# Two narrow attentions run as one pipeline of sixteen sequences, with row maxima moved into spare contraction rows

## The diff under test

The two calls become one call, one block and one unrolled schedule of 16 items (8 self, then 8 cross). A step handles a pair of heads. `step(n, at)` says what else is placed in step `at` of item `n`: the end of item `n - 1`, the preparation and first scores of item `n + 1`, the transposes of item `n + 2`. The weights of the cross attention are loaded into the same buffers during the last self items. A head fills 48 contraction rows in place of 64; for the second scores two further rows hold ones on the key side and the high and low part of the negative maximum on the query side, which DMAs put there. In the self attention the masks are products in bfloat16 for both kinds of scores, and the blocks above the diagonal are left out. One exponential and one maximum serve a pair of heads. The value products keep their order of two heads a step; their sums share one bank, and heads are copied out in groups of four. The projections, transposes and rotations keep their form, apart from the width of the low part and three PSUM banks in place of two.

```diff
-        self.bank = [ctx.enter_context(nc.psum_tensor(f"bank{i}", [P, 512], FP32)) for i in range(8)]
+        self.banks = [ctx.enter_context(nc.psum_tensor(f"bank{i}", [P, 2, 512], FP32)) for i in range(4)]
+        self.bank = [self.banks[i // 2][:, i % 2, :] for i in range(8)]
...
+class PrepOrder:
+    BANKS = 3
+    def __init__(self, uses):
+        self.bank, self.ready, self.engine, self.nth, self.free = {}, {}, {}, {}, {}
+        done, last = {"act": 0, "dve": 0}, []
+        for i, (name, item) in enumerate(uses):
+            e = "dve" if name in ("k0", "k1", "q0", "q1", "h0", "h1", "h2", "h3", "out0", "out1") else "act"
+            done[e] += 1
+            self.bank[name, item], self.ready[name, item] = i % self.BANKS, i + 1
+            self.engine[name, item], self.nth[name, item] = e, done[e]
+            self.free[name, item] = last[i - self.BANKS] if i >= self.BANKS else None
+            last.append((e, done[e]))
...
+def attention_narrow(nc, chip, rotary, self_weights, cross_weights, ctx_dram, bias_dram):
+    ITEMS = 2 * BATCH
+    PAIRS = NH // 2
     SCALE = 0.25
-    PTS = 4
+    ROWS = 3 * HW
+    SLOT_PAIRS = 3
+    VP = HW + 2
...
+    def step(n, at):
+        f = n - 1 if n >= 1 else None
+        g = n + 1 if n + 1 < ITEMS else None
+        e = n + 2 if n + 2 < ITEMS else None
+        a, b = [], []
+        if f is not None:
+            a += {0: ["h0", "h2"], 1: ["h1", "h3"]}.get(at, [])
+            b += {3: ["hT0", "hT1"] if cross(f) else [], 8: ["out0"], 9: ["out1"]}.get(at, [])
+        a, b = [(x, f) for x in a], [(x, f) for x in b]
+        if at == 2:
+            a.append(("negB", n))
+        if g is not None:
+            whole = [x for x in ("kT02", "kT03", "kT12", "kT13") if cross(g)]
+            a += [(x, g) for x in {3: ["kT01"] + whole[0:1], 4: ["q0"] + whole[1:2], 5: ["kT11"] + whole[2:3],
+                                   6: ["qT00", "qT01"], 7: ["qT03", "qT10"], 10: ["qT12"], 11: ["v0"], 12: ["qT13"],
+                                   13: ["negA"]}.get(at, [])]
+            b += [(x, g) for x in {0: ["k0"], 1: ["k1"], 2: ["kT00"], 4: ["kT10"], 5: whole[3:4] + ["q1"], 6: ["qT02"],
+                                   7: ["qT11"], 12: ["v1"]}.get(at, [])]
+            if at >= 8:
+                a.insert(0, (2 * (at - 8), g))
+                b.insert(0, (2 * (at - 8) + 1, g))
+        if e is not None:
+            a += [(x, e) for x in {14: ["xT0"]}.get(at, [])]
+            b += [(x, e) for x in {14: ["xT1"], 15: ["ctxT"] if cross(e) else []}.get(at, [])]
+        return a, b
+    order = lambda n, names: [(x, n) for x in names]
+    before = (order(0, ["xT0", "xT1", "k0", "k1", "v0", "v1", "kT00", "kT01", "q0", "kT10", "kT11", "q1"]
+                    + [f"qT{t}{i}" for i in range(4) for t in range(TILES)] + list(range(PAIRS)) + ["negA"])
+              + order(1, ["xT0", "xT1"]))
+    after = order(ITEMS - 1, ["h0", "h2", "h1", "h3", "hT0", "hT1", "out0", "out1"])
+    whole = before + [u for n in range(ITEMS) for at in range(PAIRS) for slot in step(n, at) for u in slot] + after
+    uses = PrepOrder([u for u in whole if isinstance(u[0], str)])
...
+    score, scoreT = chip.banks[0], chip.banks[1]
+    prep, hbank = [chip.bank[4], chip.bank[5], chip.bank[6]], chip.bank[7]
...
+    half = lambda h, rows: slice(64 * (h % 2), 64 * (h % 2) + rows)
+    masked = lambda bank: bank.rearrange("p (a b) -> p a b", b=SEQ)[:, :, 0:P]
...
+            for n in range(ITEMS):
+                for i, name in enumerate(("negA", "negB")):
+                    sp.wait_ge(s["prep_act"], uses.nth[name, n])
+                    for r in range(2):
+                        for l in range(2):
+                            row, at = 64 * r + ROWS + l, 16 * l + 8 * r
+                            sp.dma_start(qT[row:row + 1, n % 2, 8 * i:8 * i + 8, :].bitcast(FP32), negT[at:at + 8, i, :].bitcast(FP32))\
+                              .then_inc(s[f"{name}_there"], 16)
...
-            def second_pair(h, batch, par):
...
-                    for hh in (h, h + 1):
-                        last = pe.matmul(scoreT[hh % 2][:, cols], select[half(hh), hh:hh + 1].to_broadcast([64, P]),
-                                         negT[half(hh), par, :], start=False, stop=cross, skip_group_check=True)
...
+            def first_scores(n, pair):
+                if pair % 4 == 0:
+                    read(f"qT0{pair // 4}", n)
+                    read(f"qT1{pair // 4}", n)
+                pe.wait_ge(s["scores_read"], n * PAIRS + pair)
                 for t in range(TILES):
+                    for h in (2 * pair, 2 * pair + 1):
+                        q = qT[half(h, ROWS), n % 2, pair, t * P:(t + 1) * P]
+                        if cross(n):
+                            out, keys = score[:, h % 2, t * SEQ:(t + 1) * SEQ], SEQ
+                        else:
+                            out, keys = score[:, h % 2, t * P:t * P + (t + 1) * P], (t + 1) * P
+                        last = pe.matmul(out, q, kT[half(h, ROWS), n % 2, key_block(n, h), 0:keys],
+                                         start=(t == 0), stop=cross(n), skip_group_check=True)
+                        if cross(n) and t == TILES - 1:
                             last.then_inc(s["scores_ready"], 1)
+                if not cross(n):
+                    for h in range(2):
+                        pe.matmul(masked(score[:, h, :]), ident16[:, :], own16[:, :].unsqueeze(1).to_broadcast([P, 2, P]),
+                                  start=False, stop=True, skip_group_check=True).then_inc(s["scores_ready"], 1)
+            def second_scores(n, pair):
+                if pair % 8 == 0:
+                    pe.wait_ge(s["negA_there" if pair == 0 else "negB_there"], 64 * (n + 1))
+                pe.wait_ge(s["exp_ready"], n * PAIRS + pair)
                 for k in range(TILES):
+                    for h in (2 * pair, 2 * pair + 1):
+                        keys = kT[half(h, ROWS + 2), n % 2, key_block(n, h), k * P:(k + 1) * P]
+                        q0 = 0 if cross(n) else k * P
+                        last = pe.matmul(scoreT[:, h % 2, k * SEQ:(k + 1) * SEQ - q0], keys,
+                                         qT[half(h, ROWS + 2), n % 2, pair, q0:SEQ],
+                                         start=(k == 0), stop=cross(n), skip_group_check=True)
+                        if cross(n) and k == TILES - 1:
                             last.then_inc(s["scoresT_ready"], 1)
+                if not cross(n):
+                    for h in range(2):
+                        pe.matmul(masked(scoreT[:, h, :]), ident16[:, :], hide16[:, :].unsqueeze(1).to_broadcast([P, 2, P]),
+                                  start=False, stop=True, skip_group_check=True).then_inc(s["scoresT_ready"], 1)
...
+            for n in range(ITEMS):
+                for at in range(PAIRS):
+                    second_scores(n, at)
+                    early, late = step(n, at)
+                    for name, item in early:
+                        emit(name, item)
+                    if at == 0 and n >= 1:
+                        values(n - 1, PAIRS - 1)
+                    elif at >= 1:
+                        values(n, at - 1)
+                    for name, item in late:
+                        emit(name, item)
+            values(ITEMS - 1, PAIRS - 1)
...
+            def exponentials(n, pair):
+                act.wait_ge(s["scoresT_ready"], 2 * (n * PAIRS + pair + 1))
+                turn_ = n * PAIRS + pair
+                if turn_ >= SLOT_PAIRS:
+                    act.wait_ge(s["values_ready"], 2 * (turn_ - SLOT_PAIRS + 1))
+                cols = 2 * SEQ if cross(n) else SEQ + P
+                act.activation(probsT[:, turn_ % SLOT_PAIRS, :, 0:cols], scoreT[:, :, 0:cols], ACT.Exp, scale=SCALE)\
+                   .then_inc(s["exp_ready"], 1)
...
-                    dve.memset(tick[:, :], 0.0)
-                    for t in range(TILES):
-                        nk = (t + 1) * P
-                        at_ = C_OWN if t == 0 else C_CAUSAL
-                        dve.tensor_tensor_reduce(out=scratch2[t][:, 0:nk], in0=b[:, t * SEQ:t * SEQ + nk],
-                                                 in1=chip.const[:, at_:at_ + nk], scale=1.0, scalar=FLOOR,
-                                                 op0=ALU.add, op1=ALU.max, accum_out=mx[:, t, h:h + 1])
-                    dve.drain().then_inc(s["scores_read"], 1)
...
+            def maxima(n, pair):
+                dve.wait_ge(s["scores_ready"], 2 * (n * PAIRS + pair + 1))
+                at = pair // 8 * 16 + pair % 8
+                if cross(n):
+                    seen, to = score[:, :, :].rearrange("p h (t k) -> p h t k", t=TILES), mx[:, 0:TILES, at:at + 9:8]
+                else:
+                    seen, to = score[:, :, 0:3 * P].rearrange("p h (t k) -> p h t k", t=3), mx[:, :, at:at + 9:8]
```

(178 more changed lines are left out.)

475 lines of the change are left out of this document (164 added, 311 removed).

## The program it belongs to

```python
# self attention
q, k = _apply_rope(q), _apply_rope(k)
k, v = jnp.repeat(k, GROUP, axis=1), jnp.repeat(v, GROUP, axis=1)
scores = jnp.einsum('bhqd,bhkd->bhqk', q, k)
scores = jnp.where(causal, -jnp.inf, scores)
attn = jax.nn.softmax(scores / jnp.sqrt(jnp.float32(HD)), axis=-1)
ctx = jnp.einsum('bhqk,bhkd->bhqd', attn, v)
ctx = jnp.swapaxes(ctx, -2, -1).reshape(b, t, D)
return ctx @ Wo
# cross attention
q, k = apply_axial_rope(q, pos_map), apply_axial_rope(k, ctx_pos_map)
w = jax.nn.softmax(jnp.einsum('bqhd,bkhd->bhqk', q, k) * scale, axis=-1)
return jnp.einsum('bhqk,bkhd->bqhd', w, v).reshape(b, n, -1) @ Wout + bout
# around each of them
x = _layernorm(x + sublayer(x))
```

## Baseline

| what | value |
|---|---|
| time, median of 3 runs | 4351.02 us (4342.74 to 4356.64) |
| the profiled execution's own time | 4323.99 us |
| its span | 4322.0 us |
| TensorE matmuls busy, whole span | 3714.3 us (86%) |
| VectorE busy | 1918.8 us (44%) |
| ScalarE busy | 1308.8 us (30%) |
| first to last exponential, self attention | starts at 2110.6 and 2782.1 us |
| first to last exponential, cross attention | starts at 2891.1 and 3591.5 us |

### One profiled run, no edit

The page is one execution under the profiler, slowest core; times in us unless marked ns, Lnnn a source line. Parts: engine busy times, 40 slices in busy tenths (PEclk is TensorE's granted clock), DMA queues, the critical chain, the costliest instruction groups (busy, mean ns, idle before and its releaser), DMA issues. The chain is left out here.

```text
span 4322.0 us, 60181 instructions
## 1 busy us (share of the span) xinstructions
PE 3714.3 (86%) x20058; PEld 2564.1 (59%) x20059; DVE 1918.8 (44%) x6611; ACT 1308.8 (30%) x2941; POOL 279.3 (6%) x304
## 2 busy tenths in 40 slices
PE   7899999899999998894688887768777886799996
PEld 7667777677777776542455554434444443577775
DVE  4334433344443443214454545545555555543435
ACT  1233322333333333411232333224333344221121
POOL 2231000030000000413000000000000000000000
PEclk8999999999999999897788999879999998899998
DMA  6511111131111111444000000010000001100001
GB/s 222 176 41 53 44 39 39 48 135 42 44 41 41 46 44 68 151 136 127 1 1 2 2 1 1 1 39 3 4 3 6 4 1 40 30 10 19 10 19 39
DMA packets 83735, 191.45 MB, mean 44 GB/s; under 512 B 22416, under 2 KB 27792, under 8 KB 82456
## 3 DMA queue, kind: packets, MB, share of 16 engines
q0 software_dynamic: 31360, 94.52, 7.1%
q1 hardware_dynamic: 52192, 94.53, 6.3%
HBM read 138.56 MB, written 50.47 MB: 44 GB/s over the span
## 5 line engine op out<-in xcount | busy, mean ns | idle before, releaser
L1696 ACT ACTIVATE probsT_c<-bank 128x512 f32<-128x512 f32 x256 | 147.5, 596 | 369.6 <-PE bank L1559 369.6
L1786 DVE TENSOR_REDUCE mx_y<-bank 128x2 f32<-128x512 f32 x288 | 185.9, 688 | 153.2 <-PE bank L1534 151.9
L1696 ACT ACTIVATE probsT_y<-bank 128x512 f32<-128x512 f32 x256 | 147.7, 596 | 312.6 <-PE bank L1552 310.0
L446 PE MATMUL bank<-wo_s,work_s 128*128 128x512 f32 x512 | 228.9, 598 | 7.1 <-ACT work_s L478 3.8
L446 PE MATMUL bank<-wo_x,work_x 128*128 128x512 f32 x512 | 227.2, 594 | 5.1 <-ACT work_x L478 3.8
L478 ACT ACTIVATE work_s<-bank 128x512 f32<-128x512 f32 (+1 forms) x224 | 104.2, 465 | 355.7 <-PE bank L435 174.4
L478 ACT ACTIVATE work_x<-bank 128x256 f32<-128x256 f32 (+1 forms) x240 | 109.6, 460 | 322.9 <-PE bank L435 188.6
L583 DVE CUSTOM_DVE_ANT_0 work_x<-bank,work_x 128x256 f32<-128x256 f32 x256 | 97.8, 420 | 221.0 <-issue 221.0
L524 ACT ACTIVATE work_x<-work_x 128x256 f32<-128x256 f32 x256 | 128.3, 502 | 195.9 <-DVE work_x L588 195.9
L583 DVE CUSTOM_DVE_ANT_0 work_s<-bank,const 128x128 f32<-128x128 f32 (+1 forms) x256 | 80.8, 353 | 214.3 <-issue 214.3
L1534 PE MATMUL bank<-kT_c,qT_c 64*128 64x256 f32 x576 | 91.2, 403 | 97.3 <-DVEq L1797 96.3
(11 more groups left out here) (416 smaller groups left out, 8195.4 us busy)
## 6 DMA issues: line engine op xcount, KB each, us to landing
wq_lo_s<-wq_lo_s POOLq DMA_DIRECT2D x64, 512.0 KB, 3.6
wq_lo_x<-wq_lo_x POOLq DMA_DIRECT2D x64, 512.0 KB, 3.5
expert_rows<-table_zero SPq DMA_DIRECT2D x20, 512.0 KB, 14.1
work_m<-expert_rows SPq DMA_DIRECT2D x40, 256.0 KB, 2.6
expert_products<-work_m POOLq DMA_DIRECT2D x40, 256.0 KB, 2.7
expert_table<-table_zero SPq DMA_DIRECT2D x16, 512.0 KB, 13.7
weights_m<-expert_table SPq DMA_DIRECT2D x4, 2048.0 KB, 9.8
ug_rows<-in_L_ffn_W_gate SPq DMA_DIRECT2D x9, 512.0 KB, 3.9
```

Source lines behind the costliest of these rows:

```text
L446: last = pe.matmul(out[t][:, :], oT[:, h, t * P:(t + 1) * P], wo[:, h, :], start=(h == 0), stop=(h == H - 1), skip_group_check=True)
L1696: act.activation(probsT[:, h % PTS, :], scoreT[h % 2][:, :], ACT.Exp, scale=SCALE)\
L1786: dve.tensor_reduce(mx[:, :, h], b[:, :].rearrange("p (t k) -> p t k", t=TILES), AX.X, ALU.max)\
```

## Measured

Run time went down by 9.5%.

The changed kernel takes 3937.8 us (median of 4 runs, 3936.41 to 3943.48) against 4352.95 us: a ratio of 0.9052, interval 0.9034 to 0.907, or 415 us less. The profiled execution of the kernel after took 3938.37 us (span 3936.7), that of the kernel before 4323.99 us, 27 us under its own median of 4351.02 us. So the two traces differ by 385.3 us.

The account below looks back on a forecast made before the run. TensorE, working through a fixed order, was taken to set the pace in both attentions. Gains of 93 + 35 + 104 + 72 - 8 = 296 us took 4351 to about 4055; predicted 4060 us, likely 3970 to 4160.

Parts of the forecast that it names:

- Faster by far more than its noise: Whole kernel: 0.93 chance of faster, 0.02 within 0.3%, 0.05 slower; predicted 4060 us, likely between 3970 and 4160.
- 93 us between the attentions: Of 108.4 us between last self and first cross exponential, all but some 15 us of finishing work goes.
- 35 us for the last sequence: The last cross item prepares nothing, so its 90 us shrink to about 55 with the finish.
- 13 us for each self and 9 us for each cross sequence: Steady rounds: fewer products, shorter waits for self maxima, output and norm hidden; 104 and 72 us in all.
- Half of the busy time of the products with maxima: Products subtracting maxima, busy 54.0 and 47.6 us in 500, overlap others; removing them saves about 4 us a sequence.
- 8 us for a longer start: At the start of the joined attentions, a longer start costs about 8 us, subtracted from the gains.
- The slower way, every pair waiting for VectorE: First scores packed into eight of sixteen steps: items take 100 us or more, about 4400 us; chance of slower 0.05.

## Looking back

### Why the prediction was right in direction and too small in size

The main cause of the gain of 415 us is that TensorE no longer waits for other engines at the end of a sequence, at its start and between the attentions. From the end of the stage ahead to the last norm the two traces differ by 403 us, of which TensorE's busy time is 176 us (1244.6 to 1068.6 us); the other 227 us are idle time of TensorE, gone. In steady stretches the waits that were not for maxima were 5.4 us a self and 7.9 us a cross sequence, about 98 us in all, and none of them is left; waits for maxima are about 66 us shorter, and the rest lies between the attentions and in the last sequence. With nothing changed but each sequence finished before the next one, the changed kernel loses 140 of the 415 us, the largest loss of any single edit, though it does the same work. With the attentions merely set apart it loses 37 us, and with one unused sequence prepared at the end 48 us. In the self attention TensorE is now busy 95% of the time, and its granted clock rose from a mean of 0.86 to 0.89 to 1.00.

- **Faster by far more than its noise:** this held. The forecast was 296 us less with a range down to 3970 us; 3937.8 us lies below it.
- **93 us between the attentions:** the trace shows 92.1 us gone. The reason was partly another: with the attentions merely set apart again the kernel lost only 37 us, since a last self sequence without preparation ends 35.7 us sooner. The rest fits the unused self sequence that the kernel before prepared and the set-up of its second call: in a kernel that has the attentions apart but neither of these (and three more parts of the change undone), the last self sequence and the stretch behind it took 54 us less than in the kernel before. No run put the unused self sequence back alone.
- **35 us for the last sequence:** this was too small. From the negation of the last of its maxima to the last norm, the last sequence takes 55.6 us, as counted, but it had taken 106.0 us before, and not 90, as its finish came on top of the preparation. That is 50 us less, and with one unused sequence prepared again the kernel lost 48 us.
- **13 us for each self and 9 us for each cross sequence:** this step failed, and it is the largest part of the error. The periods fell by 19.1 us (86.1 to 67.0) and 15.4 us (89.8 to 74.4). Three things lie behind it. First, waits that were not for maxima, 5.4 us a self and 7.9 us a cross sequence, vanished altogether; I had counted only a few us for hiding the output and the norm. With each sequence finished before the next one again, a cross sequence took 83.5 us. Second, the wait for maxima fell as forecast in the self attention (9.3 to 3.3 us) and somewhat in the cross attention (8.6 to 6.1 us). Third, TensorE's busy time fell by 8 to 9 us a self and about 5 us a cross sequence, where I had counted 4. In the self attention the granted clock rose from a mean of 0.86 to 0.89 to 1.00, and no term of the sum stood for that. With the self maxima alone taken as before, in two masked passes per head on VectorE, the clock went back to 0.85 to 0.87, and a self sequence grew by 8.0 us, of which only 4.5 us were waiting. In the cross attention the clock did not rise, and no run divides the 5 us.
- **Half of the busy time of the products with maxima:** these products do cost less than their rows say, but half was still too much. With products of the same form put back in their place, on zeros, the kernel took 38 us longer, 2.5 us a self and 1.5 us a cross sequence in place of 4.
- **8 us for a longer start:** from the end of the stage ahead to the first exponential it took 74.2 us before and 75.5 us after; the cost is 1 us.
- **The slower way, every pair waiting for VectorE:** it did not come. A pair's maximum takes 1.23 us in the cross attention, and TensorE, which has other products to do meanwhile, waits only 6.1 us a cross sequence for maxima.

The two traces as a whole differ by only 385 us, because the profiled execution of the kernel before was 27 us faster than its median. In it the two attentions began 18.4 us sooner than in that of the kernel after, behind code that is the same in both; so 403 of the 415 us are seen in the traces of the changed stage.

Four parts undone in one kernel (each sequence finished before the next, the attentions apart, products on zeros where those with the maxima were, the self maxima in two passes per head) cost 207 us, half of the gain, and not the 280 us of their sum, as each fills or hides part of another's waits. Of the 208 us that stay, the trace has 95 us where the kernel before prepared its unused sequences (54 us in the last self sequence and behind it, 41 us in the last cross one). About 107 us are in the other fourteen sequences, still 6.0 us (self) and 9.1 us (cross) shorter than before. No run divides these between one exponential per pair, the blocks left out above the diagonal, three preparation banks and the order of the steps, so that part stays open.

### What to carry to other kernels

When an engine with a fixed order is busy four fifths of the time, list all that it waits for in one steady stretch, and divide by the number of sequences: here a pipeline that puts the end of one sequence and the start of the next between steps removed all waits of that list but those for maxima. A saving on TensorE's busy time should be read at the granted clock, and a change that fills waits may raise that clock too; the busy time of a row can overstate products on two halves of the rows (9.3 us a self sequence by the row, 2.5 us by putting them back). A loop that always prepares a next sequence pays for one that nobody uses; here one in the cross attention cost 48 us.

### What the runs showed of the hardware that I had not expected

TensorE's granted clock fell with short waits. With the self maxima taken in two passes per head it waited 41.8 us of 400, never longer than 2.3 us at a time, and the mean clock there was 0.87 of 2.4 GHz, against 1.00 in the changed kernel with 19.6 us of waits of at most 1.0 us. The sum of the waits alone does not settle the clock: with each sequence finished before the next one TensorE waited 43.3 us of 400, at most 2.9 us at a time, at a mean clock of 0.95. What tells these two apart stays open. The Trainium skill, "TensorE: Matmul & The Clock Gate", section "A second HAM failure mode: psum-queue depth-cycling", describes the clock going back and forth when TensorE idles briefly and often between groups of products; the mean of 0.87 in this run, between the levels of 1.2 and 2.4 GHz, agrees.

More work on TensorE made a stage faster: with every sequence finished before the next one, a cross sequence took 83.5 us at a mean clock of 0.91, and 80.7 us at 0.97 with 64 more products on zeros in it. In the changed kernel the same products also raised the clock of the cross attention (0.92 to 0.97 in the same 450 us of each trace), but a sequence took 1.5 us longer. That the clock is the reason is a reading of these traces; no run held the clock fixed.
